# Reflections' matrix products on 128 array rows with a masked column, and the small work of layers 1 to 3 put in another order around the change of blocks

**Trace summary.** How to read it: one execution, slowest core, us unless ns; L and a number is a source line. 1 busy time by engine, 2 the same in 40 slices (tenths; PEclk the granted TensorE clock), 3 DMA queues, 4 the chain that set the end, 5 groups by cost and what they waited for, 6 DMA issues and landing times. The chain is left out here.

```text
span 523.0 us, 8562 instructions; the slowest of 8 cores (517.4 to 523.0 us)
## 1 busy us (share of the span) xinstructions
PE 486.4 (93%) x2231; PEld 357.6 (68%) x2233; DVE 417.3 (80%) x2949; ACT 186.3 (36%) x409; POOL 175.5 (34%) x253
## 2 busy tenths in 40 slices
PE   3998999999999989999979599999999979998995
PEld 2677888888998868778656275444687838686573
DVE  4785988898887848778799689799999846784995
ACT  1434544114232311520372323111112846574345
POOL 2417444135243421421444042000000427900994
PEclk9997999999999969999989869999999989899999
DMA  6999100000000000000000000000000000700002
GB/s 159 309 328 270 54 1 2 1 2 1 2 2 0 2 1 2 1 1 1 2 1 1 1 1 1 1 1 1 1 1 1 1 1 1 120 2 0 1 1 81
DMA packets 12529, 17.77 MB, mean 34 GB/s; under 512 B 3008, under 2 KB 9664, under 8 KB 12480
## 3 DMA queue, kind: packets, MB, share of 16 engines
q1 hardware_dynamic: 9072, 14.58, 8.9%
q0 software_dynamic: 1664, 1.57, 1.8%
q10 hardware_dynamic: 1744, 1.07, 0.9%
HBM read 14.59 MB, written 1.05 MB: 30 GB/s over the span
## 5 line engine op out<-in xcount | busy, mean ns | idle before, releaser
L556 PE MATMUL ps<-arena,lstm_weights 128*128 128x256 f32 (+2 forms) x768 | 163.0, 365 | 3.6 <-POOL arena L434 3.6
L556 PEld LDWEIGHTS ps<-arena,lstm_weights 128*128 128x128 f32 x768 | 132.6, 195 | 18.2 <-POOL arena L434 4.0
L911 ACT ACTIVATE arena<-ps,w_bias 128x256 f32<-128x256 f32 (+2 forms) x126 | 46.6, 447 | 105.1 <-PE ps L556 103.7
L556 PE MATMUL ps<-arena,w 128*128 128x512 f32 x128 | 55.6, 594 | 0.0
L1144 DVE TENSOR_SCALAR ps<-ps 128x1 int32<-128x1 int32 x62 | 10.3, 167 | 45.6 <-PE ps L504 45.4
L556 PEld LDWEIGHTS ps<-arena,w 128*128 128x128 f32 x128 | 24.1, 190 | 29.9 <-issue 29.9
L836 ACT ACTIVATE arena<-ps 128x1024 f32<-128x1024 f32 x18 | 18.4, 1020 | 62.4 <-PE ps L556 62.4
L423 POOL TENSOR_TENSOR arena<-arena 128x256 f32<-128x256 f32 (+2 forms) x18 | 11.6, 647 | 86.0 <-ACT arena L911 85.9
L1307 DVE RECIPROCAL rc<-pivot 128x24 f32<-128x24 f32 x124 | 37.6, 303 | 0.0
L504 PE MATMUL ps<-M_and_identity 63*128 63x128 f32 (+61 forms) x124 | 30.9, 330 | 2.9 <-ACT w_rowsum L879 1.7
L1634 POOL TENSOR_TENSOR b_pro_low<-b_srcT,b_at_low 128x512 fp32r<-128x512 f32 x24 | 24.3, 1040 | 27.1 <-DVE b_at_low L2091 26.1
(11 more groups left out here) (460 smaller groups left out, 1101.7 us busy)
## 6 DMA issues: line engine op xcount, KB each, us to landing
lstm_weights<-in_WihT SPq DMA_DIRECT2D x4, 1024.0 KB, 14.4
lstm_weights<-in_WhhT SPq DMA_DIRECT2D x3, 1024.0 KB, 19.7
w<-in_L_W SPq DMA_DIRECT2D x1, 2048.0 KB, 22.6
w<-in_L_W SPq DMA_DIRECT2D x1, 1024.0 KB, 25.3
out<-lstm_weights SPq DMA_DIRECT2D x4, 256.0 KB, 2.8
x<-in_x ACTq DMA_DIRECT2D x2, 256.0 KB, 4.9
x<-in_x SPq DMA_DIRECT2D x2, 256.0 KB, 6.8
w_g<-in_Wg ACTq DMA_DIRECT2D x2, 256.0 KB, 8.3
```

The costliest lines, as they stand in the source:

```text
L556: ins = nc.tensor.matmul(out, lhsT, rhs, **flags)
L911: return a(GATE[:, (LSTM + u) % SLOTS, q, 0:n], gate_ps(LSTM + u, q, n), func, bias=bias[:, b:b + 1])
```

**Starting point.**

- time, median of 3 runs (lowest to highest): 526.55 us (526.28 to 526.91)
- the profiled execution's own time: 524.79 us
- its span, slowest core (all cores): 523.0 us (517.4 to 523.0)
- busy: TensorE, its weight loads, VectorE, ScalarE, GpSimd: 486.4, 357.6, 417.3, 186.3, 175.5 us
- first and last weight load of the reflections' first product (L504, 124 matmuls, 62 reflections): 10.2 and 261.1 us
- last product of the eigenvector chain (L539): 422.06 us
- first work of the second block (L2004, VectorE): 427.90 us
- granted clock, share of full speed: 130-180, 180-230, 280-330, 390-425 us: 1.00, 0.90, 0.86, 1.00

**Reference program.**

```python
# layer 0: two graph convolutions, then LSTMs over windows of 1, 2, 3 and 4 nodes
# layer 1: three convolutions with adj * adj, 256 -> 512 -> 1024 -> 256
# layer 2: spectral, needs all eigenvectors of a 64 x 64 matrix
deg = sum(A, 0) + sum(A, 1) - diagonal(A)
L_norm = d_inv_sqrt[:, None] * (diag(deg) - A) * d_inv_sqrt[None, :]
_, U = eigh(L_norm)
h = relu(einsum('mn,bnd->bmd', U.T, x) @ W1 + b1)
out = einsum('nm,bmd->bnd', U, h @ W2 + b2)
# layer 3: attention over 512 edges, 4 heads, then an output product
```

**Change tried.** The products of a reflection read all 128 partitions. The first takes the masked column `xcol` (M's column times a mask of the rows above) as its spread operand, and both write and read only the columns still in use, `at + 1` or `at`, where 128 and 64 were read before. To have `xcol` ready for the next reflection VectorE computes the new column by itself, in six single-column operations (`m0_x`, `tv_x`, `tu_x`, `tg_x`, `m_x` and the last one into `xcol`), in place of one multiply behind the update of M; the products wait for that column. `REFLECT_COLS` and `SETUP_COLS` are larger.

Around the change of blocks: the units W2U and B2U come after layer 1's second product on TensorE, with the head sums on ScalarE in the middle of its evictions; GpSimd makes the edge masks ahead of the product for the head sums, and normalizes the second half of X, which ScalarE did; VectorE scales the last two of the eight tiles of `XWQ`, ScalarE the other six; the banks for the second block's seeds are opened at other points. In the second block one pair of graphs is issued ahead of `shares()`, and `t_share` comes after the variances.

```diff
 
-REFLECT_COLS = 1650
+REFLECT_COLS = 1750
 
 REFLECT_AT = 2 * T
-SETUP_COLS = 13000
+SETUP_COLS = 14600
...
+                if n == 1:
+                    pool.wait_ge(S.filled, XTU + 2)
+                    for q in range(HALF, TILES):
+                        g.tensor_scalar(X[:, q, :], X[:, q, :], nmean[:, q:q + 1], rstd[:, q:q + 1], ALU.add, ALU.mult)
 
             layer_norm(TOK, 0)
 
+            pool.wait_ge(S.emptied, COLS + 1)
+            g.tensor_scalar(E.DST[:, :], dst_f[:, :], node[:, 0:1], None, ALU.is_equal).then_inc(S.dst_made, 1)
+            chain(g.tensor_scalar(E.SRC[:, :], src_f[:, :], node[:, 0:1], None, ALU.is_equal))
+            pool.wait_ge(S.dst_made, 1)
+            chain(g.tensor_tensor(E.GS[:, :], E.SRC[:, :], E.DST[:, :], ALU.add))
+
+            pool.wait_ge(S.emptied, AA + 1)
+            g.tensor_tensor(E.ES[0:N, :], E.ES[0:N, :], E.SRC[0:N, :], ALU.mult).then_inc(S.z_in, 1)
             pool.wait_ge(S.emptied, WCU + 1)
             pool.wait_ge(S.w23_in, 16 * L23_DMAS)
             g.tensor_tensor(PARTS[:, :, :], E.W[:, :, Q_AT:V_AT],
                             E.a_row[:, :].rearrange("p (o d) -> p o d", o=1).to_broadcast([P, 2, D]), ALU.mult)\
                 .then_inc(S.parts_sb, 1)
-
-            pool.wait_ge(S.emptied, COLS + 1)
-            g.tensor_scalar(E.DST[:, :], dst_f[:, :], node[:, 0:1], None, ALU.is_equal).then_inc(S.dst_made, 1)
-            chain(g.tensor_scalar(E.SRC[:, :], src_f[:, :], node[:, 0:1], None, ALU.is_equal))
-            pool.wait_ge(S.dst_made, 1)
-            chain(g.tensor_tensor(E.GS[:, :], E.SRC[:, :], E.DST[:, :], ALU.add))
-
-            pool.wait_ge(S.emptied, AA + 1)
-            g.tensor_tensor(E.ES[0:N, :], E.ES[0:N, :], E.SRC[0:N, :], ALU.mult).then_inc(S.z_in, 1)
             for c in range(CH):
                 chain(g.tensor_scalar(E.SRCT[:, c, :], E.colm[:, 0:N], ecol[:, 0, c:c + 1], None, ALU.is_equal))
...
                     at = N - 1 - k
-                    x = hh.M[0:at, at:at + 1].to_broadcast([at, P])
-                    pe.wait_ge(S.column_sb, k + 1)
+                    x = hh.sc[:, 39:40].to_broadcast([P, P])
+                    own_and_unit = hh.MI[:, :].rearrange("p (h n) -> p h n", h=2)[:, :, 0:at + 1]
+                    products = E7[:, 0:2 * N].rearrange("p (h n) -> p h n", h=2)[:, :, 0:at + 1]
+                    pe.wait_ge(S.column_sb, 2 * k + 1)
                     if k == 0:
                         pe.wait_ge(S.rowsum_sb, 1)
-                    mm(E7[:, 0:2 * N], x, hh.MI[0:at, :], start=True, stop=True).then_inc(S.ax_ps, 1)
-                    mm(E6[:, N:2 * N], ident[0:N, at - 1:at].to_broadcast([N, P]), hh.M[0:N, :],
+                    mm(products, x, own_and_unit, start=True, stop=True).then_inc(S.ax_ps, 1)
+                    mm(E6[:, N:N + at], ident[:, at - 1:at].to_broadcast([P, P]), hh.M[:, 0:at],
                        start=True, stop=True).then_inc(S.rows_ps, 1)
                     yield REFLECT_COLS
...
 
+            pe.wait_ge(S.dst_made, 1)
+            mm(slot(AA)[0:N, 0, :], E.adjT[:, :], E.DST[0:N, :], start=True, stop=True).then_inc(S.filled, 1)
+            for h in range(2):
+                for j in range(2):
+                    out = slot(WSU + 2 * h + j)
+                    pe.wait_ge(S.emptied, S1U + 2 * h + 2)
...
+                    pe.wait_ge(S.emptied, WSU + 2 * h + 2)
+                    for o in range(2):
+                        oc = 2 * j + o
+                        for kc in range(4):
+                            last = mm(out[:, o, :], W2[:, kc, oc * P:(oc + 1) * P], WS[:, h, kc, :],
+                                      start=(kc == 0), stop=(kc == 3))
+                    last.then_inc(S.filled, 1)
             for unit, left_side in ((W2U, lambda kc: W2T[:, kc, :]),
...
                 last.then_inc(S.filled, 1)
-            for u in range(3):
-                open_for_seed(HID + u, S.opened if u == 0 else S.opened_late)
+                if h == 0:
+                    open_for_seed(HID)
             for _ in eigen:
                 pass
+            open_for_seed(HID + 1, S.opened_late)
+            pe.wait_ge(S.last_sb, 2)
+            open_for_seed(HID + 2, S.opened_late)
 
...
                     empty(S1U + 2 * h + j, S1[:, 4 * h + 2 * j:4 * h + 2 * j + 2, :], ACT.Relu)
-            act.wait_ge(S.parts_sb, 1)
-            for c in range(2):
-                for head in range(HEADS):
-                    d = slice(head * D // HEADS, (head + 1) * D // HEADS)
-                    last = a(PARTS[:, c, d], PARTS[:, c, d], ACT.Copy, scale=0.2, accum_out=E.W[:, c, A_AT + head:A_AT + head + 1])
-            last.then_inc(S.wa_sb, 1)
-            for unit, out in ((W2U, E.W2c), (B2U, E.b2c)):
-                act.wait_ge(S.filled, unit + 1)
...
                     empty(S2U + 4 * h + j, S2[:, h, 2 * j:2 * j + 2, :], ACT.Relu)
+                if h == 0:
+                    act.wait_ge(S.parts_sb, 1)
+                    for c in range(2):
+                        for head in range(HEADS):
+                            d = slice(head * D // HEADS, (head + 1) * D // HEADS)
+                            last = a(PARTS[:, c, d], PARTS[:, c, d], ACT.Copy, scale=0.2, accum_out=E.W[:, c, A_AT + head:A_AT + head + 1])
+                    last.then_inc(S.wa_sb, 1)
+            for unit, out in ((W2U, E.W2c), (B2U, E.b2c)):
+                act.wait_ge(S.filled, unit + 1)
+                a(out[:, :], banks(unit)[:, 0, 0:V_AT - A_AT], ACT.Copy).then_inc(S.emptied, 1)
             act.wait_ge(S.norm_sb[0], 1)
...
 
-                if h == 0:
-                    act.wait_ge(S.norm_sb[0], 2)
-                else:
-                    act.wait_ge(S.scale_sb, 2)
                 act.wait_ge(S.filled, unit + 1)
-                for t in range(HALF):
+                for t in range(HALF if h == 0 else HALF // 2):
                     last = a(out[:, 4 * h + t, :], by_tiles(unit)[:, t, :], ACT.Copy, scale=rstd[:, 4 * h + t:4 * h + t + 1])
                 return last
...
                   ACT.Copy).then_inc(S.emptied, 1)
-            for h in range(2):
-                scaled(XWQU + h, XWQ, h).then_inc(S.emptied, 1)
-            norm_scale(3)
+            scaled(XWQU, XWQ, 0).then_inc(S.emptied, 1)
             act.wait_ge(S.opened, SEEDS.index(HID) + 1)
             a(banks(HID).rearrange("p b (t n) -> p (b t) n", n=HIDDEN),
               E.b1[:, :].rearrange("p (o n) -> p o n", o=1).to_broadcast([P, TILES, HIDDEN]), ACT.Copy)
+            scaled(XWQU + 1, XWQ, 1).then_inc(S.emptied, 1)
 
...
             last.then_inc(S.blocks_made, 1)
-            tick(v.tensor_copy(hh.MI[0:N, N:2 * N], ident[0:N, 0:N]))
...
             tridiagonal_vectors(nc, dve, S, hh, tri, ident, E7, tick, after, link, keep)
+            dve.wait_ge(S.scale_sb, 2)
+            dve.wait_ge(S.filled, XWQU + 2)
+            for t in range(TILES - 2, TILES):
+                v.tensor_scalar(XWQ[:, t, :], banks(XWQU + 1)[:, 1, t % 2 * D:(t % 2 + 1) * D], rstd[:, t:t + 1], None,
+                                ALU.mult).then_inc(S.last_sb, 1)
 
...
     c, ntau, u, kappa, tv, tg = (sc[:, q:q + 1] for q in range(24, 30))
+    tu_x, tg_x, m0_x, m_x, tv_x = (sc[:, q:q + 1] for q in range(30, 35))
+    next_x = above[:, first:at]
     xcol = sc[:, 39:40]
 
     n2 = mx[:, at:at + 1]
 
+    dve.wait_ge(S.column_sb, 2 * k + 1)
+    t_m0_x = tick(v.tensor_tensor(m0_x, M[:, first:at], next_x, ALU.mult))
     dve.wait_ge(S.ax_ps, k + 1)
     t_guess = tick(v.tensor_scalar(guess.bitcast(I32), n2.bitcast(I32), 0.5, float(SQRT_MAGIC), ALU.mult, ALU.add))
...
     t_tv = tick(v.tensor_tensor(tv, vcol, ntau, ALU.mult))
+    t_tv_x = tick(v.scalar_tensor_tensor(tv_x, xcol, ntau, next_x, ALU.mult, ALU.mult))
     after(t_u_row)
     t_kappa = tick(v.tensor_tensor_reduce(hh.junk[:, 2, rest], U[:, rest], V[:, rest], ntau, 0.0, ALU.mult, ALU.add,
                                           kappa))
     after(t_u)
+    after(t_m0_x)
     t_tu = tick(v.tensor_scalar(tu, u, ntau, None, ALU.mult))
+    t_tu_x = tick(v.scalar_tensor_tensor(tu_x, u, ntau, next_x, ALU.mult, ALU.mult))
     after(t_tv)
     t_m = tick(v.scalar_tensor_tensor(M[:, rest], U[:, rest], tv, M[:, rest], ALU.mult, ALU.add))
     after(t_tu)
     after(t_kappa)
     t_tg = tick(v.scalar_tensor_tensor(tg, tv, kappa, tu, ALU.mult, ALU.add))
+    after(t_tu_x)
+    after(t_tv_x)
+    t_tg_x = tick(v.scalar_tensor_tensor(tg_x, tv_x, kappa, tu_x, ALU.mult, ALU.add))
+    t_m_x = tick(v.scalar_tensor_tensor(m_x, U[:, first:at], tv_x, m0_x, ALU.mult, ALU.add))
+    after(t_m)
     after(t_tg)
-    after(t_m)
     v.scalar_tensor_tensor(M[:, rest], xrow[:, rest], tg, M[:, rest], ALU.mult, ALU.add).then_inc(S.column_sb, 1)
-
-    dve.wait_ge(S.column_sb, k + 2)
-    tick(v.tensor_tensor(xcol, M[:, first:at], above[:, first:at], ALU.mult))
+    after(t_tg_x)
+    after(t_m_x)
```

(51 more changed lines are left out.)

**Estimate beforehand.** It took TensorE's queue and VectorE's chain as both nearly full, VectorE the limit after the change. Savings of 12 to 16 us (reflections), 3 to 5 (later waits), 2 to 3 (change of blocks), at most 1: about 18, so 508.5 us, range 501 to 518.

**Effect.** The kernel now needs 3.8% more time.

The changed kernel takes 545.15 us (median of 4 runs, 543.48 to 548.05), against 526.73 us for the kernel before, timed beside it: a ratio of 1.0379, 95% interval 1.0343 to 1.0414. It is slower by some 18 us, and the forecast of 508.5 us was wrong in its sign. The profiled execution took 548.05 us, its slowest core 546.2 us.

What follows compares the result with a forecast made beforehand.

Steps and rivals of the forecast that it cites:

- the forecast of 508.5 us: Whole kernel: predicted time 508.5 us, range 501 to 518; chance of being faster by over 0.2% put at 0.90.
- The step that failed: VectorE's path in a reflection: single-column operations add about 0.2 us to 3.03 us, since most fill gaps between dependent operations.
- 0.1 less for the shorter product: VectorE's path in a reflection: the shorter first product takes off about 0.1 us.
- the end of TensorE's lag behind the signal: Reflections: TensorE should arrive at the next product without its present lag; no separate size given.
- A period 0.2 to 0.25 us shorter, with VectorE then the limit: Reflections: period falls from 3.96 us by 0.2 to 0.25, 12 to 16 us over 62; VectorE then limits.
- TensorE was to get back 0.3 to 0.45 us per reflection: Reflections' two products: the pair falls from 0.77 to 0.45 us, giving TensorE back 19 to 28 us over 62.
- TensorE's surplus: After the reflections: TensorE's regained time removes some 3 to 5 us of VectorE's later waits for products.
- the new order 2 to 3 us off its wait at the change of blocks: Change of blocks: earlier bank openings, shared scaling and GpSimd's normalizing save 2 to 3 of VectorE's 4.7 us idle.
- The new order in layers 2 and 3: Second block: the new order is worth 1 us at most.
- The way in which it saw itself fail: Reflections: serial added operations lengthen each by 0.2 us, 12 us in all, TensorE's savings become waiting; 536 us; slower 0.07.

**Why the prediction was wrong.**

**The main cause.** VectorE's path from the first operation of a reflection to the signal that its column is ready grew, and in the changed kernel that path, not TensorE, sets the pace of the 62 reflections: the next product began within 0.1 us of the signal in 57 of the 61 periods on the slowest core, in the kernel before in 17. By the medians over the cores the last reflection's product starts at 282.8 us in place of 257.7, 25.1 us later. With the masked column taken from one multiply, in place of the six single-column operations, and all else of the change left in, the last reflection starts at 260.0 us and the kernel takes 523.6 us in place of 545.15. So the six operations cost 22.8 of the 25.1 us. They cost in two ways:

- *Waiting for GpSimd, 16.6 us.* Four of the operations read two tensors from SBUF. Beside GpSimd they are stretched: of the 248 (four in each of 62 reflections) 52 took over 0.3 us, up to 0.76 in place of 0.21, and 48 of the 52 ended within 0.02 us of the end of a GpSimd operation. With one input of each of the four in PSUM, and the same six operations, none of the four took over 0.222 us; the last reflection started at 266.2 us and the kernel took 530.64 us. The Trainium skill, "SBUF — State Buffer", section "SBUF: two separate sides", says that a VectorE operation with two SBUF inputs and a GpSimd operation that reads SBUF take a shared pair of ports by an exclusive lock, for a whole instruction. The trace agrees by those 48 ends.
- *Standing in series, 6.2 us.* That is the step from 266.2 to 260.0 us, from six operations without the stretches to one multiply. The multiply lost some 4.8 us beside GpSimd itself (mean 237 ns, median 160), so the length of the path costs nearer 11 us, an estimate. In a reflection without stretched operations the path was 3.54 us after and 3.03 before.

**The step that failed: the single-column operations were to add about 0.2 us to VectorE's path, since most would fill gaps.** Without a stretch they added 0.51 us, and the stretches 0.25 us more on average (means of 278, 248, 301 and 284 ns against medians of 210, 208, 214 and 225). Operations that depend on nothing recent still took 0.12 to 0.13 us each from start to start. Near 150 us the prediction's sum was 0.2 us more for these operations, 0.1 less for the shorter product and the end of TensorE's lag behind the signal, worth 0.35 us by the trace (0.41 before, 0.06 after); the trace has 0.51 more, 0.05 less and 0.35 less, so a period of 4.07 us in place of 3.96. The lag did go; the path's term was mis-sized, and the waits for GpSimd were not in the sum. The stretches could have been foreseen in part: in the kernel before, the multiply that they replaced had a median of 160 ns and a longest of 680, but there it lay behind the signal, where VectorE had nothing to do but wait.

**A period 0.2 to 0.25 us shorter, with VectorE then the limit: wrong, and taken from the wrong reflection.** The period of 3.96 us was read near 150 us, where TensorE, still at layer work, reached the next product 0.4 us behind the signal. From 59 to 123 us VectorE already was the limit in most reflections: the kernel before ran 18 periods there with a median of 3.71 us, down to 3.59. Two of them in its timeline:

```profile
111.43 0.48 PE L504 MATMUL ps<-M_and_identity 39*128 39x128 f32 x2 [0.29 <-DVE M_and_identity L1198]
115.02 0.48 PE L504 MATMUL ps<-M_and_identity 38*128 38x128 f32 x2
118.62 0.48 PE L504 MATMUL ps<-M_and_identity 37*128 37x128 f32 x2
```

The changed kernel, in reflections six columns wider, without a stretched operation:

```profile
101.34 0.46 PE L510 MATMUL ps<-M_and_identity,scalars 128*128 128x92 f32 x2 [0.44 <-DVE scalars L1222]
105.51 0.46 PE L510 MATMUL ps<-M_and_identity,scalars 128*128 128x90 f32 x2 [0.43 <-DVE scalars L1222]
```

That is 3.6 us before and 4.17 after; in the changed kernel's own reflection of 39 columns, near 129 us, it was 4.11. Where VectorE was the limit there was nothing to win on TensorE, and any longer path was paid in full.

**TensorE was to get back 0.3 to 0.45 us per reflection: right, but off the path.** The pair of products holds TensorE for 0.44 us in place of 0.77. The Trainium skill, "TensorEngine Tiling (Array Packing)", section "Key Properties", says that a change of tiling mode drains TensorE; the fall would fit that, but the products also became narrower, and no run parted the two. What was won turned into waiting: TensorE's idle time ahead of the first product rose from 2.9 to 41.8 us, and it waited 7.87 us at one of the chain's last products, with no layer work left. With the masked column from one multiply the kernel still was no faster than with the old products: 523.6 us against 521.51 with the reflections put back and the rest of the change kept.

**TensorE's surplus, the time won on the products, was to take 3 to 5 us off VectorE's later waits, and the new order 2 to 3 us off its wait at the change of blocks: the amount came, the first part by luck.** From the last reflection to the second block it was 166.1 us before and 158.2 after. With the reflections put back, and the new order of the small work around the change of blocks kept, it was 157.5 us, so it is the new order that gives these 8 us, and not TensorE's surplus. The wait at the change fell from 4.7 to 1.42 us, with 0.88 us of VectorE's new scaling of two tiles put ahead of it.

**The new order in layers 2 and 3, the second block, was to be worth 1 us at most: it lost time.** Core by core the second block grew from 95.0 to 98.8 us (medians), and its mean granted clock fell from 0.95 to 0.90. With the reflections put back it took 100.4 us with its new order and 96.7 with its old one, and the kernel 521.51 and 517.94 us. How much of this the clock makes, and how much the order itself, no run shows.

Together, by differences of the medians over the cores: 25.1 us lost in the reflections, 7.9 won from there to the second block, 4.8 lost in the second block (3.9 core by core), which is the 22.0 us between the spans (518.7 and 540.7). The medians of the times, which go by the slowest core, differ by 18.4 us.

The terms of the prediction add up to 17 to 25 us; its 18 us lie at the low end, without a reason given. The way in which it saw itself fail, added operations in series on VectorE and TensorE's savings turned into waiting, is what happened. That was priced at 12 us, without the waits for GpSimd, and its chance was put at 0.07; the 536 us named for it are 9.5 us above the time before, not 12.

**What to carry to other kernels.**

When two engines hand a chain to and fro, read the period over the whole stretch and ask at each part who waits last; one reflection is no sample. An operation moved ahead of the signal costs its spacing however small it is (here 0.12 to 0.13 us for one column), unless it falls into a true wait, and if it has two SBUF inputs it can cost a GpSimd operation's length too, which one input in PSUM takes away. Where a change joins several ideas, time them apart: here the small reordering of the first block gained, the second block's lost, and the reflections' change hid both.

**What the runs showed of the hardware that was not expected.**

- A VectorE operation on one column, 0.21 us long, took up to 0.76 us when both tensor inputs lay in SBUF and GpSimd was at work, and never over 0.222 us in the same place with one input in PSUM. Over 62 reflections of four such operations this was 16.6 us.
- TensorE's granted clock fell to its lower level (0.50 of full speed, 1.2 of 2.4 GHz) for the whole 10 us ahead of the second block in the changed kernel, where TensorE was busy 3.7 of 10 us. In the kernel with the reflections put back, TensorE was busy 8.7 of those 10 us, and the clock stayed at 1.00.
